# A two-layer mixing and feed-forward kernel on one core: first quantiser leaf filled by ScalarE, copies and Sinkhorn units in another order

## The chip, the core and the metric

One core of a Trainium2 chip runs the kernel. Its engines work side by side and meet through semaphores: TensorE (PE, with its weight loads PEld), VectorE (DVE), ScalarE (ACT), GpSimd (POOL) and SyncE (SP), which issues the DMAs. The metric is the device time of one execution in microseconds, as a median of several. The trace shown is of one execution, taken by the hardware profiler.

## The reference, cut to what matters

4096 rows of 512 floats pass through two residual layers.

```python
# layer 0: per row, four streams of 128
h = einsum(x, weights[condition])                 # a 32x32 matrix per batch entry
logits = rmsnorm(h) @ [W_res | W_pre | W_post].T
H_res = (1-g)*I + g*sinkhorn_log(logits_res, num_iters=50)   # a 4x4 matrix per row
y = (softmax(logits_pre) . streams(h)) @ W_branch
x = x + H_res . streams(h) + softmax(logits_post) * y
# layer 1: the weight is quantised once
cb = codebook / max(abs(codebook))                # 128 entries
idx = searchsorted((cb[:-1]+cb[1:])/2, (weight + lora)/scale)
w_eff = cb[idx]*scale + lora
u = x @ w_eff.T
out = x + layernorm(relu(u @ up_w)**2 @ down_w + top2sum(u @ gate_w) * (u @ fc1 @ expert @ fc2))
```

## The kernel before

The rows are worked off in four quarters of eight tiles of 128 rows, and each quarter in two groups of four tiles.

**Start-up.** VectorE makes the quantiser from the codebook: a search over seven levels leaves a short list of leaves (a lower bound and a value each, in `leaf`, their number in `cnt`). It builds two diagonal matrices (L1013, semaphore `diag_ok`), TensorE multiplies them by ones to spread the leaves over all partitions (N_LEAF, its 6th preparation product), and ScalarE copies them to `leaf`. VectorE then adds the low-rank part to the weight (L1026), normalises (L1030), sets `weff` to zero (L1032) and walks through the leaves in a loop (L1034 to L1042): one compare (`mask`) and one predicated copy of 2048 elements for each leaf. In this run the loop makes seven passes. Four more operations (L1044 to L1047) finish `weff`, on which TensorE waits with all folded weights. Meanwhile TensorE makes `sel`, the 32x32 matrices of each tile, by 2 x 16 selection products from a one-hot matrix (L1020), GpSimd spreads them (`bd`), and TensorE runs `layer0(0)`, which gives `h` and the logits. GpSimd turns the sums of squares into `rms` by a power, in two steps (L377 to L379). VectorE waits for that at the start of `first_logits(0)`, L1071, from which its Sinkhorn of quarter 0 follows: 50 iterations, in units of three, 16 units, with an `absorb` behind unit 7 for which ScalarE computes logarithms and exponentials.

**Quarter q, VectorE.** The mixing of the quarter's second four tiles is interleaved with one unit of quarter q+1's Sinkhorn each (`early`, four times; L1154 are the mixing steps). After the first of them stands `routing(q, 0)`, and then `add_routed(q, 0)` (L1260, adds the shared and the routed product of a tile), the softmaxes, the units up to 7, `absorb`, unit 8, `add_routed(q, 1)`, and so on to `add_routed(q, 7)`. ADV = 3 units are made ahead, before the quarter begins. The first two quarters are passes of a loop (L1326), the last two are written out.

**Quarter q, TensorE.** For each group: eight `up` products, then for each tile j a routed product (`routed`, into the bank RB) and eight shared ones (`shared`, L526 sb<-dn,rT). The fourth routed product stands inside the third shared one. The fourth shared product waits for `add_routed` of the second tile, which frees its bank; the transposes of the next group (L668) stand between its parts, the first of them behind its first eighth.

**Quarter q, ScalarE.** `rts` copies (L925) take RB over to SBUF and free it for the next routed product. Between them stand `squares` and `normalise` of finished tiles and `sink_absorb`, which waits for VectorE's `absorb`. ScalarE works in order, so what stands behind a waiting instruction waits too. Behind the `rts` copies come `parts`, the copies of the transposed rows, and GpSimd's `low_row` (L439) behind these. GpSimd also makes the sixth of the mixing that VectorE leaves out (`last_stream`, L455 to L466), `branch_input` (L400, L404), `inverse_deviation` and `finish`.

## Time and profile before

| | us |
|---|---|
| median of 3 runs | 824.74 (823.85 to 824.79) |
| the profiled execution | 822.52 |
| its span in the trace | 820.8 |
| busy: PE, DVE, POOL, ACT | 713.8, 628.3, 375.8, 288.0 |
| mean granted clock of TensorE | 0.939 of full speed |

The span is the time from the first to the last instruction of the execution; 1.7 us lie around it. A row of the timeline names the start, the duration, the engine, the line, what is written from what, and in brackets how long the engine had stood idle before and what released it. The mean granted clock says how much of the time TensorE ran at its higher level.

### The profile page before, as it was taken

How to read it: one execution, taken by the hardware profiler on the slowest of the kernel's cores; microseconds unless marked ns; L12 is line 12 of the kernel's file. 1: busy time of each engine (PE TensorE's matmuls, PEld its weight loads, DVE VectorE, ACT ScalarE, POOL GpSimd, SP SyncE). 2: the span in 40 equal slices, each digit the busy share in tenths (PEclk: the TensorE clock that was granted, in tenths of full speed). 3: DMA queues.
4: the chain of work that ended last, by engine and by line, in shares of the span. 5: the costliest groups of instructions: out<-in, count | busy, mean ns of one | idle time of the engine just before them, and what ended most of it. 6: DMA issues, size and time to landing. Idle time of an engine off the chain costs nothing.

```text
span 820.8 us, 12991 instructions
## 1 busy us (share of the span) xinstructions
PE 713.8 (87%) x2810; PEld 470.7 (57%) x2810; DVE 628.3 (77%) x3109; ACT 288.0 (35%) x571; POOL 375.8 (46%) x466
## 2 busy tenths in 40 slices
PE   5796989116895999999969999999799999999994
PEld 2773447105652676657645767566457656656751
DVE  7899999999999979687999697889996964800000
ACT  2161336113301453535214436252135225225421
POOL 3114347027203872249337731484368358434633
PEclk9997999656996999999989999999899999999998
DMA  8303015000003111011011110120001112000001
GB/s 240 119 2 102 0 47 185 0 0 2 0 2 97 46 34 32 2 39 65 0 64 65 39 39 0 39 65 1 13 2 51 40 38 65 1 13 14 27 13 38
DMA packets 20191, 33.71 MB, mean 41 GB/s; under 512 B 3976, under 2 KB 5128, under 8 KB 20128
## 3 DMA queue, kind: packets, MB, share of 16 engines
q1 hardware_dynamic: 20128, 33.06, 12.1%
q14 instruction: 46, 0.38, 0.2%
q8 instruction: 17, 0.28, 0.1%
HBM read 24.66 MB, written 8.39 MB: 40 GB/s over the span
## 4 chain that ended last, share of the span: by engine, by line
PE 47%; DVE 29%; issue 15%; POOL 4%; DVEq 2%; ACT 2%; DMA 0%; POOLq 0%; ACTq 0%
PE sb L526 20%; PE rb L526 11%; PE ub L526 9%; DVE x L1154 5%; PE tb L526 4%; DVE uv L1184 3%; DVE red L1183 3%; DVE uv L1179 3%; DVE red L1177 2%; DVE kt L1181 2%; DVE kt L1175 2%; PE ub L668 1%; DVEq L1191 1%; POOL z L425 1%; DVE lz L1127 1%
## 5 line engine op out<-in xcount | busy, mean ns | idle before, releaser
L526 PE MATMUL sb<-dn,rT 128*128 128x512 f32 x512 | 231.8, 597 | 4.5 <-DVE z L1260 4.5
L526 PEld LDWEIGHTS sb<-dn,rT 128*128 128x128 f32 x512 | 95.6, 191 | 102.1 <-issue 94.7
L1154 DVE SCALAR_TENSOR_TENSOR x<-h,coef,x 128x128 f32<-128x128 f32 x448 | 148.4, 383 | 0.7 <-issue 0.3
L361 POOL TENSOR_TENSOR held<-none 128x1 f32<-128x1 f32 x68 | 14.9, 219 | 269.5 <-ACT junk L884 189.4
L1260 DVE SCALAR_TENSOR_TENSOR z<-sb,rts 128x512 f32<-128x512 f32 x32 | 22.0, 686 | 99.5 <-issue 68.3
L1183 DVE TENSOR_REDUCE red<-kt 128x16 f32<-128x64 f32 (+1 forms) x356 | 82.2, 267 | 1.6 <-DVE red L1183 0.4
L439 POOL TENSOR_TENSOR x1T_lo<-hT,x1T_hi 128x512 fp32r<-128x512 f32 x32 | 46.7, 1460 | 77.6 <-ACT hT L764 77.6
L526 PE MATMUL ub<-x1T_hi,w_hi 128*128 128x512 f32 x256 | 72.9, 407 | 1.6 <-ACT rT L899 0.9
L1184 DVE RECIPROCAL uv<-red 128x16 f32<-128x16 f32 (+1 forms) x356 | 71.9, 239 | 1.2
L1179 DVE RECIPROCAL uv<-red 128x16 f32<-128x16 f32 (+1 forms) x356 | 72.0, 239 | 0.9 <-DVE red L1177 0.4
L526 PE MATMUL ub<-x1T_hi,w_lo 128*128 128x512 f32 x256 | 71.3, 401 | 0.0
L526 PE MATMUL ub<-x1T_lo,w_hi 128*128 128x512 f32 x256 | 70.7, 399 | 0.0
L1175 DVE TENSOR_TENSOR kt<-kb,uv 128x64 f32<-128x64 f32 (+1 forms) x356 | 66.0, 223 | 4.5 <-DVE uv L1184 2.7
L899 ACT ACTIVATE rT<-ub 128x512 f32<-128x512 f32 x64 | 38.0, 594 | 88.9 <-PE ub L526 88.9
L1181 DVE TENSOR_TENSOR kt<-kb,uv 128x64 f32<-128x64 f32 (+1 forms) x356 | 65.8, 221 | 0.4 <-DVE kt L1181 0.4
L1177 DVE TENSOR_REDUCE red<-kt 128x16 f32<-128x64 f32 (+1 forms) x356 | 64.2, 217 | 0.8 <-DVE red L1177 0.4
L526 PE MATMUL rb<-w_hi,x1T_hi 128*128 128x512 f32 x128 | 45.5, 480 | 21.3 <-ACT rts L925 16.8
L925 ACT ACTIVATE rts<-rb,rw 128x512 f32<-128x512 f32 x32 | 21.9, 683 | 100.4 <-PE rb L526 100.4
L526 PEld LDWEIGHTS ub<-x1T_hi,w_hi 128*128 128x128 f32 x256 | 46.8, 191 | 17.8 <-issue 3.3
L668 PE MATMUL ub<-ident,x 128*128 128x128 f32 x128 | 21.2, 293 | 40.5 <-DVE held L963 40.5
L526 PEld LDWEIGHTS ub<-x1T_hi,w_lo 128*128 128x128 f32 x256 | 49.6, 194 | 11.0
L526 PEld LDWEIGHTS ub<-x1T_lo,w_hi 128*128 128x128 f32 x256 | 49.3, 194 | 11.3 <-POOL x1T_lo L439 0.7
(196 smaller groups left out, 1247.1 us busy)
## 6 DMA issues: line engine op xcount, KB each, us to landing
xin<-in_x_dram SPq DMA_DIRECT2D x32, 256.0 KB, 4.5
x<-in_x_dram SPq DMA_DIRECT2D x32, 256.0 KB, 2.7
out_dram<-x SPq DMA_DIRECT2D x32, 256.0 KB, 2.0
dn<-in_L_ffn_up_w_dram SPq DMA_DIRECT2D x1, 2048.0 KB, 9.6
dn<-in_L_ffn_down_w_dram SPq DMA_DIRECT2D x1, 2048.0 KB, 10.6
h<-in_L_cond_weight_dram SPq DMA_DIRECT2D x1, 1024.0 KB, 8.4
z<-in_L_ffn_fc_w_dram SPq DMA_DIRECT2D x2, 512.0 KB, 7.2
rT<-in_L_cond_weights_dram SPq DMA_DIRECT2D x4, 64.0 KB, 4.3
```

The source lines that it names most:

```text
L439: pool.tensor_tensor(x1T[1][:, :, s], hT[:, t % 2, :, :], x1T[0][:, :, s], ALU.subtract).then_inc(lo_ok, 1)
L526: return nc.tensor.matmul(o, lhsT=l, rhs=r, start=start, stop=stop)
L668: i = nc.tensor.transpose(UB[j % 2][:, k * P:(k + 1) * P], x1[:, g * GT + j, k * P:(k + 1) * P], ident[:, :])
L899: nc.scalar.activation(rT[:, c, :], UB[c % 2][:, :], ACT.Relu).then_inc(U_ev, 1)
L1154: v.scalar_tensor_tensor(xs, src, c, xs, ALU.mult, ALU.add).then_inc(mix, 1)
L1175: return v.tensor_tensor(kt[:, t, :, :], kep[:, t, :, :], uv[:, 1, t, :].unsqueeze(2).to_broadcast(full), ALU.mult)
L1177: return v.tensor_reduce(red[:, 0, t, :], kt[:, t, :, :], AX.X, ALU.add)
L1179: return v.reciprocal(uv[:, 0, t, :], red[:, 0, t, :])
L1181: return v.tensor_tensor(kt[:, t, :, :], kep[:, t, :, :], uv[:, 0, t, :].unsqueeze(3).to_broadcast(full), ALU.mult)
L1183: return v.tensor_reduce(red[:, 1, t, :], kt[:, t, :, :].rearrange("p t i j -> p t j i"), AX.X, ALU.add)
L1184: return v.reciprocal(uv[:, 1, t, :], red[:, 1, t, :])
L1260: v.scalar_tensor_tensor(z[:, t % 4, :], SB[t % 2][:, :], 1.0, rts[:, t % 2, :], ALU.mult, ALU.add, accum_out=zsum[:, t % 4:t % 4 + 1]).th ...
```

## The change

**Start-up.** The condition is loaded second instead of sixth, and its one-hot matrix is made ahead of the tree search. The product that spreads the leaves moves behind the fourth of the selection products, its number becomes 6 instead of 5 and that of the transposed small weights 5. ScalarE fills `weff` with the value of leaf 0 (`filled`), VectorE waits for that instead of writing zeros, and its loop runs from leaf 1.

**ScalarE's order in a group.** The third `rts` copy moves ahead of `normalise` and `sink_absorb`, and each `normalise` moves behind the next `rts`.

**VectorE's order.** ADV becomes (0, 2, 3, 0): no unit ahead of quarter 0, two ahead of quarter 1, three ahead of quarter 2. What is not made ahead comes after `add_routed(q, 0)`, before `absorb`. The quarters are written out, without the loop.

```diff
-        N_LBT, N_DELTA, N_LEAF, N_WT, N_SEL = 0, 1, 5, 6, 7
+        N_LBT, N_DELTA, N_WT, N_LEAF, N_SEL = 0, 1, 5, 6, 7
...
-        ADV = 3
+        ADV = (0, 2, 3, 0)
...
             for half in range(2):
+                if half == 0:
+                    leaves = prep_bank(N_LEAF)
                 b = prep_bank(N_SEL + half)
                 for d in range(T // 2):
+                    if (half, d) == (0, LEAF_AT):
+                        pe.wait_ge(diag_ok, 2)
+                        mm(leaves[:, 0:2 * NCB], ones[:, :], diag.rearrange("p a b -> p (a b)"), True, True).then_inc(P_ps, 1)
...
+            act.wait_ge(P_ev, N_LEAF + 1)
+            copy(weff.rearrange("p o i -> p (o i)"), leaf[:, 1, 0:1].to_broadcast([P, KC * D])).then_inc(filled, 1)
...
-                        if j in (1, 2):
+                        if j == 1:
                             squares(q, t - 1)
-                            normalise(q, t - 1)
-                        if more and (g, j) == (0, 1):
-                            sink_absorb(q + 1)
+                        if j == 2:
+                            normalise(q, t - 2)
+                            if more and g == 0:
+                                sink_absorb(q + 1)
+                            squares(q, t - 1)
+                        if j == 3:
+                            normalise(q, t - 2)
...
-            dve.wait_ge(P_ev, N_LEAF + 1)
+            dve.wait_ge(P_ev, N_DELTA + KC)
             link(v.tensor_tensor(wnat, wnat, delta, ALU.add))
...
-            link(v.memset(wide[1], 0.0))
-
-            with dve.Fori(0, v.value_load(cnt[0:1, 0:1], min_val=1, max_val=NCB)) as j:
+            dve.wait_ge(P_ev, N_LEAF + 1)
+            dve.wait_ge(filled, 1)
+            hold()
+
+            with dve.Fori(1, v.value_load(cnt[0:1, 0:1], min_val=2, max_val=NCB)) as j:
...
-                early(ADV, GT)
-                routing(q, 0)
-                early(ADV + 1, GT + 1)
-                early(ADV + 2, GT + 2)
-                early(ADV + 3, GT + 3)
+                for t in range(GT):
+                    early(ADV[q] + t, GT + t)
+                    if t == 0:
+                        routing(q, 0)
                 add_routed(q, 0)
                 if more:
                     softmaxes(q + 1)
-                if more:
-                    units(q + 1, ADV + 4, ABSORB - ADV - 4)
+                    units(q + 1, ADV[q] + GT, ABSORB - ADV[q] - GT)
                     absorb(q + 1)
...
                 if prepares:
-                    units(q + 2, 0, 1)
-                    units(q + 2, 1, 1)
+                    units(q + 2, 0, 2)
                 add_routed(q, GT + 2)
                 if prepares:
-                    units(q + 2, 2, 1)
+                    units(q + 2, 2, ADV[q + 1] - 2)
                 add_routed(q, GT + 3)
...
-            units(1, 0, ADV)
-            with dve.Fori(0, NQ - 2) as q:
-                quarter(q, q % 2, True, True)
-            quarter(NQ - 2, (NQ - 2) % 2, True, False)
-            quarter(NQ - 1, (NQ - 1) % 2, False, False)
+            for q in range(NQ):
+                quarter(q, q % 2, q < NQ - 1, q < NQ - 2)
```

TensorE in the start-up stands like this before, from the last product of the low-rank part to the selection products (`xpre,ones` is the leaf product, `ident,ybr` the small weights, `uv,rT` the selection).

```order
L526 MATMUL ub<-gammab,betab 128x512 [waits P_ev]
L526 MATMUL ub<-xpre,ones 128x256 [waits P_ev,diag_ok]
L550 MATMUL sb<-ident,ybr 128x24 [waits P_ev,ld_wst]
L550 MATMUL sb<-ident,ybr 128x24 x3
L526 MATMUL sb<-uv,rT 128x32 [waits P_ev,onehot_ok,ld_cw]
L526 MATMUL sb<-uv,rT 128x32 x15
L526 MATMUL ub<-uv,rT 128x32 [waits P_ev]
```

And after, from the same product.

```order
L528 MATMUL ub<-gammab,betab 128x512 [waits P_ev]
L548 MATMUL ub<-ident,ybr 128x24 [waits P_ev,ld_wst]
L548 MATMUL ub<-ident,ybr 128x24 x3
L528 MATMUL sb<-uv,rT 128x32 [waits P_ev,onehot_ok,ld_cw]
L528 MATMUL sb<-uv,rT 128x32 x3
L528 MATMUL sb<-xpre,ones 128x256 [waits diag_ok]
L528 MATMUL sb<-uv,rT 128x32 x12
```

The wait for the diagonals now stands behind the small weights and four selection products.

ScalarE in the first group of a quarter stands like this before, from `normalise` of the first tile to the fourth `rts` copy (`z<-z,lnr` is `normalise`, `lns` and `kb` are `sink_absorb`, `nmean` and `junk` are `squares`).

```order
L891 ACTIVATE z<-z,lnr 128x512 [waits dev_ok]
L845 ISA
L846 ACTIVATE lns<-uv 128x64 [waits sk_ready]
L845 REGISTER_ALU
L846 ACTIVATE kb<-lz 128x128 [waits sk_ready]
L925 ACTIVATE rts<-rb,rw 128x512 [waits sh_rd,rt_ps]
L881 REGISTER_ALU
L882 ACTIVATE nmean<-zsum 128x1 [waits sh_rd]
L884 ACTIVATE junk,zsq<-z,nmean 128x512 [waits mean_ok]
L891 ACTIVATE z<-z,lnr 128x512 [waits dev_ok]
L925 ACTIVATE rts<-rb,rw 128x512 [waits sh_rd,rt_ps]
```

And after, from the third `rts` copy to the second `normalise`.

```order
L930 ACTIVATE rts<-rb,rw 128x512 [waits sh_rd,rt_ps]
L896 ACTIVATE z<-z,lnr 128x512 [waits dev_ok]
L850 ISA
L851 ACTIVATE lns<-uv 128x64 [waits sk_ready]
L850 REGISTER_ALU
L851 ACTIVATE kb<-lz 128x128 [waits sk_ready]
L886 REGISTER_ALU
L887 ACTIVATE nmean<-zsum 128x1 [waits sh_rd]
L889 ACTIVATE junk,zsq<-z,nmean 128x512 [waits mean_ok]
L930 ACTIVATE rts<-rb,rw 128x512 [waits sh_rd,rt_ps]
L896 ACTIVATE z<-z,lnr 128x512 [waits dev_ok]
```

The third `rts` copy has left the place behind `sink_absorb`; the fourth still stands behind it and behind `squares` of the second tile, which waits for `add_routed(q, 1)`.

VectorE ahead of the mixing of quarter 0 ends its units and enters the loop over quarters before.

```order
L1184 RECIPROCAL uv<-red 128x16 [waits sk] x2
L1326 UNCONDITIONAL_BRANCH
L1326 ISA
L963 MEMSET held 128x1 [waits ld_x14]
L1200 ISA
L1175 TENSOR_TENSOR kt<-kb,uv 128x128 [waits sk]
```

And after, where these rows follow the first iteration directly.

```order
L1193 TENSOR_REDUCE red<-kt 128x16 [waits sk] x2
L1194 RECIPROCAL uv<-red 128x16 [waits sk] x2
L972 MEMSET held 128x1 [waits ld_x14]
L1185 TENSOR_TENSOR kt<-kb,uv 128x128 [waits sk]
L1164 SCALAR_TENSOR_TENSOR x<-h,coef,x 128x128
```

The three units between the first iteration and the first interleaved mixing step are gone from here, and so is the branch.

## Rows read from the trace of the kernel before

**Rows 1.** The page: its head, and part 4, the chain by engine.

```profile
span 820.8 us, 12991 instructions
...
PE 47%; DVE 29%; issue 15%; POOL 4%; DVEq 2%; ACT 2%; DMA 0%; POOLq 0%; ACTq 0%
```

**Rows 2.** Timeline of VectorE, start-up (start, duration, instruction, idle before and releaser).

```profile
17.46 1.05 DVE L1020 TENSOR_SCALAR uv<-lzr,pidf 32x32 f32<-32x32 f32 x4
...
24.20 1.76 DVE L1032 MEMSET x<- 128x2048 f32 x1 [0.49 <-DVE x L1030]
27.14 0.17 DVE L1035 COPY cur<-prods 128x2 f32 x1 [1.18 <-issue]
...
58.98 2.29 DVE L1044 TENSOR_TENSOR x<-x 128x2048 f32<-128x2048 f32 x1
...
68.76 1.48 DVE L1071 TENSOR_TENSOR lg<-lgr,rms 128x192 f32<-128x192 f32 x1
```

**Rows 3.** Timeline of TensorE, start-up.

```profile
17.35 1.22 PE L526 MATMUL ub<-xpre,ones 128*128 128x256 f32 x2 [3.05 <-DVE xpre L1013]
...
68.33 5.57 PE L526 MATMUL ub<-x,z 128*128 128x512 f32 x8 [7.67 <-DVE x L1047]
73.74 3.60 PE L526 MATMUL sb<-x,z 128*128 128x512 f32 x8
```

**Rows 4.** Timeline of ScalarE, start-up.

```profile
14.34 0.60 ACT L778 ACTIVATE h<-ub 128x512 f32<-128x512 f32 x1 [1.11 <-PE ub L526]
```

**Rows 5.** Timeline of GpSimd, start-up.

```profile
59.10 3.52 POOL L379 TENSOR_TENSOR rms<-rms,mhalf 128x7 f32<-128x7 f32 x1
...
63.90 2.46 POOL L379 TENSOR_TENSOR rms<-rms,mhalf 128x1 f32<-128x1 f32 x1
...
145.36 0.56 POOL L379 TENSOR_TENSOR rms<-rms,mhalf 128x1 f32<-128x1 f32 x1
```

**Rows 6.** Timeline of TensorE, first groups of quarters 0, 1 and 2.

```profile
260.23 2.07 PE L526 MATMUL rb<-w_hi,x1T_hi 128*128 128x512 f32 x4 [5.68 <-ACT rts L925]
...
270.50 0.60 PE L668 MATMUL ub<-ident,x 128*128 128x128 f32 x4
...
426.83 2.08 PE L526 MATMUL rb<-w_hi,x1T_hi 128*128 128x512 f32 x4 [6.61 <-ACT rts L925]
...
437.41 0.60 PE L668 MATMUL ub<-ident,x 128*128 128x128 f32 x4
...
591.63 2.08 PE L526 MATMUL rb<-w_hi,x1T_hi 128*128 128x512 f32 x4 [4.55 <-ACT rts L925]
...
603.36 0.60 PE L668 MATMUL ub<-ident,x 128*128 128x128 f32 x4
```

**Rows 7.** Timeline of VectorE, first groups of quarters 0, 1 and 2.

```profile
264.83 0.69 DVE L1260 SCALAR_TENSOR_TENSOR z<-sb,rts 128x512 f32<-128x512 f32 x1
...
275.96 0.69 DVE L1260 SCALAR_TENSOR_TENSOR z<-sb,rts 128x512 f32<-128x512 f32 x1
...
374.25 0.06 DVE L963 MEMSET held<- 128x1 f32 x1 [2.41 <-issue]
...
431.44 0.69 DVE L1260 SCALAR_TENSOR_TENSOR z<-sb,rts 128x512 f32<-128x512 f32 x1
...
596.11 0.64 DVE L1260 SCALAR_TENSOR_TENSOR z<-sb,rts 128x512 f32<-128x512 f32 x1
```

**Rows 8.** VectorE's mixing steps grouped: quarter 0's third early, then quarter 2's second.

```profile
L1154 DVE SCALAR_TENSOR_TENSOR x<-h,coef,x 128x128 f32<-128x128 f32 x12 | 3.8, 315 | 0.0
...
L1154 DVE SCALAR_TENSOR_TENSOR x<-h,coef,x 128x128 f32<-128x128 f32 x12 | 6.1, 510 | 0.0
```

**Rows 9.** Timeline of GpSimd in quarter 0: `last_stream`, then `branch_input`.

```profile
195.02 1.04 POOL L455 TENSOR_TENSOR prods<-h,coef 128x512 f32<-128x512 f32 x1
...
268.01 1.91 POOL L400 TENSOR_TENSOR ybr<-h,coef 128x1024 f32<-128x1024 f32 x1
270.00 2.36 POOL L404 TENSOR_TENSOR xpre<-xpre,ybr 128x1024 f32<-128x1024 f32 x1
```

More of the change, by code:

```diff
@@ L194, in adaln_ffn @@
         weff_ok = sem("weff_ok")
+        filled = sem("filled")
         quant = sem("quant")
@@ L259, in adaln_ffn @@
         PARTS = ((0, 0), (1, 0), (0, 1))
+        LEAF_AT = 4
         GATES_AT = 2
@@ L271, in _ @@
             sp.dma_start(cb, codebook.rearrange("(o b) -> o b", o=1).to_broadcast([P, NCB])).then_inc(ld_cb, 16)
+            sp.dma_start(condi, cond.rearrange("(o b) -> o b", o=1).to_broadcast([P, SEQ])).then_inc(ld_cond, 16)
             sp.dma_start(lB, lora_B.rearrange("(o p) r -> p o r", p=P)).then_inc(ld_lora, 16)
@@ L275, in _ @@
             sp.dma_start(wnat, weight.rearrange("(o p) i -> p o i", p=P)).then_inc(ld_w, 16)
-            sp.dma_start(condi, cond.rearrange("(o b) -> o b", o=1).to_broadcast([P, SEQ])).then_inc(ld_cond, 16)
             for g in range(GB):
@@ L542, in _ @@
                 mm(b[:, :], lBT[:, o * P:(o + 1) * P], lA, True, True).then_inc(P_ps, 1)
-            pe.wait_ge(diag_ok, 2)
-            b = prep_bank(N_LEAF)
-            mm(b[:, 0:2 * NCB], ones[:, :], diag.rearrange("p a b -> p (a b)"), True, True).then_inc(P_ps, 1)
             pe.wait_ge(ld_wst, 48)
@@ L778, in _ @@
                 nc.scalar.activation(delta[:, o, :], PB[n % 4][:, :], ACT.Copy, scale=LORA).then_inc(P_ev, 1)
+            out_of(N_WT, wT[:, :, :].rearrange("p k n -> p (k n)"), PB[N_WT % 4][:, 0:KC * NH])
             out_of(N_LEAF, leaf.rearrange("p a b -> p (a b)"), PB[N_LEAF % 4][:, 0:2 * NCB])
-            out_of(N_WT, wT[:, :, :].rearrange("p k n -> p (k n)"), PB[N_WT % 4][:, 0:KC * NH])
+            act.wait_ge(P_ev, N_LEAF + 1)
+            copy(weff.rearrange("p o i -> p (o i)"), leaf[:, 1, 0:1].to_broadcast([P, KC * D])).then_inc(filled, 1)
             for half in range(2):
@@ L986, in _ @@
             link(v.tensor_scalar(thr[:, 0:NCB - 1], thr[:, 0:NCB - 1], 0.5, None, ALU.mult))
+            dve.wait_ge(ld_cond, 16)
+            link(v.tensor_copy(condf, condi))
+            for g in range(GB):
+                s = slice(T * g, T * g + T)
+                v.tensor_scalar(onehot[s, :], condf[s, g:SEQ:GB], pidf[s, 0:1], None, ALU.is_equal).then_inc(onehot_ok, 1)
             link(v.memset(lo, -FAR))
@@ L1013, in _ @@
                 v.tensor_scalar(diag[:, a, :], ident[:, :], col[:, a:a + 1], None, ALU.mult).then_inc(diag_ok, 1)
-            dve.wait_ge(ld_cond, 16)
-            link(v.tensor_copy(condf, condi))
-            for g in range(GB):
-                s = slice(T * g, T * g + T)
-                v.tensor_scalar(onehot[s, :], condf[s, g:SEQ:GB], pidf[s, 0:1], None, ALU.is_equal).then_inc(onehot_ok, 1)
             dve.wait_ge(scale_ok, 1)
             link(v.reciprocal(rscl, scl))
-            dve.wait_ge(P_ev, N_LEAF + 1)
+            dve.wait_ge(P_ev, N_DELTA + KC)
             link(v.tensor_tensor(wnat, wnat, delta, ALU.add))
@@ L1031, in _ @@
             wide = [a.rearrange("p o i -> p (o i)") for a in (nrm, weff, delta)]
-            link(v.memset(wide[1], 0.0))
-            with dve.Fori(0, v.value_load(cnt[0:1, 0:1], min_val=1, max_val=NCB)) as j:
+            dve.wait_ge(P_ev, N_LEAF + 1)
+            dve.wait_ge(filled, 1)
+            hold()
+            with dve.Fori(1, v.value_load(cnt[0:1, 0:1], min_val=2, max_val=NCB)) as j:
                 v.tensor_copy(cur[:, :], leaf[:, :, bass.ds(j, 1)].rearrange("p a b -> p (a b)")).then_inc(quant, 1)
-                dve.wait_ge(quant, 3 * j + 1)
+                dve.wait_ge(quant, 3 * j - 2)
                 v.tensor_scalar(mask, wide[0], cur[:, 0:1], None, ALU.is_gt).then_inc(quant, 1)
-                dve.wait_ge(quant, 3 * j + 2)
+                dve.wait_ge(quant, 3 * j - 1)
                 hold()
                 v.copy_predicated(wide[1], mask, cur[:, 1:2].to_broadcast([P, KC * D])).then_inc(quant, 1)
-                dve.wait_ge(quant, 3 * j + 3)
+                dve.wait_ge(quant, 3 * j)
                 hold()
```

## The prediction

> **What bounds the kernel now.** I read the chain of work first [rows 1]. TensorE holds 47% of it and VectorE 29%, so the bound changes hands, and each edit has to be priced in its own stretch. Three timelines then show where. In the start-up VectorE is the bound: TensorE stands idle for 7.67 us until `weff` is done at about 68.3 us [rows 3], and VectorE goes on without a gap to `first_logits(0)` at 68.76 [rows 2], on which all of quarter 0's Sinkhorn follows. From there to the end TensorE is nearly always busy, except for one wait in the first group of each of the quarters 0, 1 and 2: the fourth routed product waits for ScalarE's third `rts` copy, by 5.68, 6.61 and 4.55 us [rows 6]. That copy stands behind `sink_absorb`, which waits for VectorE. What comes next in the same place is the fourth shared product. It needs the second `add_routed`, which VectorE starts at 264.83, 431.44 and 596.11 [rows 7]. I use the first transposes of the next group as the marker of this place: 270.50, 437.41 and 603.36 [rows 6]. They come one eighth of a shared product, about 0.9 us, behind its start.
>
> **Start-up.** The removed pass: seven passes and the way to the next operation lie between 27.14 and 58.98 [rows 2], 31.84 us or 4.55 each. One pass less is -4.5 us. The removed zeros: they begin at 24.20 and take 1.76 [rows 2]. The tiny wait that stands there instead costs next to nothing, and the 1.18 us of loop entry behind them stays. With the leaves no longer waited for ahead of the low-rank sum I take -2.0, between 1.8 and 2.2. So `weff` is done 6.5 us earlier, at about 61.8.
>
> Is the fill hidden? Making the one-hot first (1.05 us and a cast ahead of it [rows 2]) moves the diagonals from about 17.3 [rows 3] to 18.6. The leaf product of 1.2 us ends near 19.9, its copy near 20.4. A copy of 512 elements takes ScalarE 0.60 us [rows 4], so 2048 take at most four of them, 2.4 us, which ends at 22.8. VectorE arrives at about 23.9, a little before the zeros began. The cover is 1.1 us of VectorE's normalising, and a fill slower than that costs the excess once. The selection products, of which four now run ahead of the leaves, end some 0.7 us earlier, and so do `bd`, `layer0(0)` and its sums of squares. The low-rank loads go out one DMA issue later, and the low-rank part has more than 3 us to spare: TensorE idled 3.05 us behind it [rows 3].
>
> What is late next is GpSimd's `rms`. Before, it took 3.52 and 2.46 us and ended at 66.36 [rows 5], 2.4 us ahead of its use. VectorE will now stand at `first_logits(0)` at 62.3. The first power ends near 61.9 (59.10 + 3.52 - 0.7). The second took 2.46 us while VectorE worked and 0.56 in quarter 1's run of the same operation [rows 5]. With VectorE silent I take the short one and 0.8 us for the two small operations ahead of it: `rms` is there at 63.3. So the start-up gains 68.76 - 63.3 = **5.45 us**. The bounds are 6.5 (`rms` no longer waited for) and 3.1 (both powers as slow as before, 65.7). TensorE's preparation and the `absorb` of quarter 0 shift by at least as much, so the mixing of quarter 0 and its first `up` products start 5.45 earlier.
>
> **Quarter 0.** The three units ahead go behind `add_routed(0, 0)`, so VectorE's work up to the second `add_routed` is the same in another order. TensorE's third and fourth routed products no longer wait, but they run into the fourth shared one, which waits for 264.83 + 0.69 plus whatever VectorE loses. It loses something: the first interleaved mixing now falls into the 15 us in which GpSimd makes `last_stream`, from 195.02 on [rows 9]. Where this happened before, twelve mixing steps took 6.1 us in place of 3.8 [rows 8], and the other three 0.4 more; I take 2.5 us, between none and 5.7 (the dearest tile, estimated at twice this row and a little more). The second `add_routed` then ends at 268.0, the marker is at 268.95 instead of 270.50: -1.55. TensorE has stood for long by then, since the other waits of this group are also gathered here, so I charge the low clock that follows idleness: behind 7.67 us of it eight records took 5.57 us, the next eight at the higher clock 3.60 [rows 3], 2.0 us. Net **+0.45**.
>
> **Quarter 1.** ADV is 2 instead of 3, so one unit more stands before `absorb`. Two units with one `add_routed` between take 275.96 - 264.83 = 11.13 us [rows 7], less 0.69 and halved 5.2 a unit: +5.2. The unit's former place, behind the sixth tile, gives nothing back, as VectorE waits there for TensorE's last product anyway. The loop's back edge does: the first interleaved mixing of quarter 1 begins behind 2.41 us in which VectorE waits for nothing that the profile shows [rows 7], and written out this goes. The second `add_routed` ends at 432.13 + 5.2 - 2.4 = 434.9, the marker is 435.85 against 437.41, -1.55, and 2.0 us of low clock come back for some 7 us of idleness: **+0.45**. If the 2.41 us stay: +2.9.
>
> **Quarter 2.** Its units stay where they were, only ScalarE's order helps. Without the 4.55 us and about 2.0 of low clock behind it [rows 3, 6], TensorE would reach the marker at 596.8. The second `add_routed` ends at 596.75 [rows 7], the marker follows at 597.7: -5.7. TensorE idles only a microsecond or two, and I add no low clock. What is late next is GpSimd: `branch_input`'s second stream, 1.91 + 2.36 us [rows 9], is released by the same `add_routed` and now stands ahead of the `low_row` copies, which before came behind it without meeting it. I charge 1.3 of its 4.3 us, between 0 and 4.3. Net **-4.4**. The last quarter has no such wait and keeps its length. The other moved `normalise` calls delay the output and reload of a tile by some microseconds, which nobody awaits so early.
>
> **The sum.** -5.45 + 0.45 + 0.45 - 4.4 = -8.95 us. Against the profiled execution, 822.52, this is 813.6; that execution lies 2.2 below the median of the runs, 824.74, and on this basis I predict **815.8 us**.
>
> **A rule against it.** Rows 8 show steps slowed but not stopped: twelve lose 2.3 us in all. The Trainium skill, "SBUF — State Buffer", section "SBUF: two separate sides", says that VectorE's instructions with two SBUF inputs and GpSimd's instructions lock a shared pair of ports for a whole instruction, and that the other one fully blocks. By that, each step of the first mixing of quarter 0 could wait out its neighbour; the trace agrees that they collide, and leaves open how often.
>
> **The rivals.**
> - *The steps collide every time* (the rule above). Each of fifteen steps waits half of a GpSimd instruction of up to 1.04 us [rows 9]: 7.8 in place of 2.5, so 821.1. Rows 8 speak against it.
> - *`rms` takes the start-up's gain.* Both powers stay slow, since they run while VectorE finishes `weff`: 3.1 instead of 5.45, so 818.2. For it: 3.52 us for seven columns. Against it: VectorE is silent during the second.
> - *More is hidden.* No loss to GpSimd in quarter 0 and no low clock behind the waits, since routed products have just run: quarters 0 and 1 give -3.1 in all in place of +0.9, and quarter 2 the whole -5.7: 810.5.
> - *ScalarE's order does nothing.* The fourth shared product waits in quarter 2 as long as the fourth routed one did: -4.4 falls away, 820.2. With the `rms` rival as well 822.6, which is no change. Against it stand 596.75 and 603.36, which lie 6.6 us apart.
> - *Slower: GpSimd holds VectorE up for a whole instruction at each step.* The place is the first mixing of quarter 0, behind which the second `add_routed` and with it TensorE wait, so each microsecond passes through to the end. Fifteen steps of 1.04 us are 15.6 in place of 2.5: 828.9. It ends above 826.4 from 0.88 us a step on, which would put the second `add_routed` of quarter 0 near 279 on the clock of before. Against it: `last_stream` is over some 15 us after 195.02, when part of these steps are still to come, and rows 8 show 0.2 us a step.
>
> **How the numbers follow.** Forecast 0.46, collision every time 0.08, `rms` 0.13, more hidden 0.13, ScalarE's order without effect 0.07, that with `rms` 0.06, held up by whole instructions 0.07. A measurement of this kernel can tell 0.2%, 1.6 us, from no change, so 823.1 is the edge. Faster: all but the last two, 0.87; the same 0.06; slower 0.07. The best ends of all terms together (-6.5 - 1.55 - 1.55 - 5.7) would give 809.4, the worst above 824. I leave out the slower case and the one without change, 0.13, and a little at the lower end: **810 to 821.5**.
>
> **What would show it.** The page after should have VectorE's loop with six passes, `weff` near 62 and `first_logits(0)` near 63.3, released by GpSimd. TensorE's wait for `rts` should be gone from the first groups, and in its place should stand waits of the fourth shared product for `add_routed`: 6 us or more in quarter 0, 7 in quarter 1, 1 to 2 in quarter 2. The 2.4 us ahead of quarter 1's mixing should be gone. I am wrong if `first_logits(0)` comes after 66, if the fill is waited for, if the wait in quarter 2 is longer than 4 us, or if TensorE stands at a new place in the second groups.

## The result and the profile after

The changed kernel takes 805.93 us (805.34 to 807.39, 5 runs) against 824.74 (823.85 to 828.05, 5 runs beside it): 0.9775 of the time before, interval 0.9753 to 0.9798. That is 9.9 us less than the predicted 815.8 and 4.1 us below the low end of the range. The sign was right, the sum was too small.

The profiled execution took 807.39 us. Its page, head and part 4, and the granted clock in the 40 slices:

```profile
span 805.6 us, 11719 instructions
...
PEclk9999988757996899999998999999999999999998
...
PE 47%; DVE 30%; issue 12%; POOL 6%; ACT 2%; DVEq 1%; DMA 1%; POOLq 0%; SPq 0%; ACTq 0%
```

"Issue", time in which an engine waits for nothing that the profile shows, fell from 15% to 12% of the chain [rows 1], and GpSimd's share rose from 4% to 6%. The start-up, first VectorE's timeline (start, duration, instruction, idle before and releaser):

```profile
52.25 2.29 DVE L1054 TENSOR_TENSOR x<-x 128x2048 f32<-128x2048 f32 x1
...
64.05 1.87 DVE L1081 TENSOR_TENSOR lg<-lgr,rms 128x192 f32<-128x192 f32 x1 [2.06 <-POOL rms L381]
...
115.72 0.29 DVE L1134 TENSOR_TENSOR lz<-lz,lns 128x128 f32<-128x128 f32 x1 [0.32 <-ACT lns L851]
```

then GpSimd's and TensorE's:

```profile
57.09 2.16 POOL L363 TENSOR_TENSOR held<-none 128x1 f32<-128x1 f32 x1 [22.08 <-ACT tb L812]
...
59.51 3.39 POOL L381 TENSOR_TENSOR rms<-rms,mhalf 128x7 f32<-128x7 f32 x1
...
63.30 0.55 POOL L381 TENSOR_TENSOR rms<-rms,mhalf 128x1 f32<-128x1 f32 x1
```

```profile
61.60 5.16 PE L528 MATMUL ub<-x,z 128*128 128x512 f32 x8 [2.50 <-DVE x L1057]
```

The end of the loop moved from 58.98 to 52.25 [rows 2], `weff` is done at 61.55, and TensorE's wait for it is 2.50 instead of 7.67 us [rows 3]. `first_logits(0)` comes at 64.05 instead of 68.76, held by GpSimd's `rms` for 2.06 us. The first groups of quarters 0, 1 and 2, TensorE:

```profile
261.13 2.07 PE L528 MATMUL sb<-dn,rT 128*128 128x512 f32 x2 [15.11 <-DVE z L1270]
263.00 1.06 PE L671 MATMUL ub<-ident,x 128*128 128x128 f32 x4
...
425.40 2.08 PE L528 MATMUL sb<-dn,rT 128*128 128x512 f32 x2 [4.90 <-DVE z L1270]
427.27 1.06 PE L671 MATMUL ub<-ident,x 128*128 128x128 f32 x4
...
585.97 1.12 PE L528 MATMUL sb<-dn,rT 128*128 128x512 f32 x2 [1.43 <-DVE z L1270]
586.93 0.60 PE L671 MATMUL ub<-ident,x 128*128 128x128 f32 x4
```

and the second `add_routed`, VectorE:

```profile
260.44 0.63 DVE L1270 SCALAR_TENSOR_TENSOR z<-sb,rts 128x512 f32<-128x512 f32 x1
...
424.70 0.64 DVE L1270 SCALAR_TENSOR_TENSOR z<-sb,rts 128x512 f32<-128x512 f32 x1
...
585.27 0.64 DVE L1270 SCALAR_TENSOR_TENSOR z<-sb,rts 128x512 f32<-128x512 f32 x1
```

No wait for `rts` is left [rows 6]. In its place stands the one that was forecast, of the fourth shared product for the second `add_routed` [rows 7]: 15.1, 4.9 and 1.4 us. In quarter 1 it is shorter than the forecast 7 us. The markers (first transposes of the next group) moved from 270.50, 437.41 and 603.36 to 263.00, 427.27 and 586.93.

What the first groups do not show is the second half of quarters 0 and 1. The view by stretches, four microseconds behind the gates' transposes (busy time of PE, PEld, DVE, ACT, POOL with counts, then the granted clock and the DMA), of the kernel before:

```profile
292.00:296.00 4.00, 3.65 (x16) 3.05 (x17) 2.43 (x20) 2.32 (x6) 3.60 (x6) 0.75 0.00 0
459.00:463.00 4.00, 3.72 (x16) 3.14 (x17) 2.51 (x21) 2.24 (x6) 3.60 (x6) 0.78 0.00 0
```

and of the changed kernel:

```profile
286.00:290.00 4.00, 3.66 (x20) 3.16 (x21) 2.44 (x21) 2.30 (x6) 3.60 (x6) 1.00 0.00 0
450.00:454.00 4.00, 3.63 (x20) 3.15 (x21) 2.41 (x21) 2.34 (x6) 3.60 (x6) 1.00 0.00 0
```

The same work, with the same short stand of TensorE ahead of it (0.9 us), ran partly at the lower of its two levels (1.2 and 2.4 GHz) before, and at the higher one after: a granted clock of 0.75 is half of the time at the lower one. Such a time is called a low stretch below. From the gates' transposes to the last `add_routed` of the quarter it took 78.78 us before (292.35 to 371.13) and 77.19 after (286.34 to 363.53); in quarter 1 78.75 and 77.18. That is 1.6 us in each, which no step of the prediction had, and which the change did not aim at: the stand ahead of it was left as it was.

### The profile page after: what moved, and what is told of

Read it like the earlier page. It is cut to its first block, busy times and chain, and to the rows that moved or that the text cites. A ratio compares the mean times of both kernels' runs of the same rounds, so it can differ in the third digit from the quotient of the medians.

```text
span 805.6 us, 11719 instructions
## 1 busy us (share of the span) xinstructions
PE 711.4 (88%) x2810; PEld 469.4 (58%) x2810; DVE 615.0 (76%) x3104; ACT 289.0 (36%) x572; POOL 373.7 (46%) x466
## 4 chain that ended last, share of the span: by engine, by line
PE 47%; DVE 30%; issue 12%; POOL 6%; ACT 2%; DVEq 1%; DMA 1%; POOLq 0%; SPq 0%; ACTq 0%
PE sb L528 19%; PE ub L528 10%; PE rb L528 10%; PE tb L528 6%; DVE uv L1194 5%; DVE red L1193 4%; DVE x L1164 4%; DVE uv L1189 4%; DVE red L1187 3%; DVE kt L1185 3%; DVE kt L1191 3%; PE ub L671 1%; POOL x1T_lo L441 1%; POOL ybr L402 1%; DVEq L1201 1%
## 5 line engine op out<-in xcount | busy, mean ns | idle before, releaser
L528 PE MATMUL ub<-x1T_hi,w_lo 128*128 128x512 f32 x256 | 69.3, 393 | 0.0
L528 PE MATMUL ub<-x1T_lo,w_hi 128*128 128x512 f32 x256 | 68.7, 390 | 0.5 <-POOL x1T_lo L441 0.5
L427 POOL TENSOR_TENSOR z<-z,gammab 128x512 f32<-128x512 f32 x32 | 44.3, 1384 | 46.0 <-ACT z L896 45.9
## 6 DMA issues: line engine op xcount, KB each, us to landing
dn<-in_L_ffn_down_w_dram SPq DMA_DIRECT2D x1, 2048.0 KB, 10.6
```

What stands on the lines that cost most here:

```text
L427: pool.tensor_tensor(z[:, s, :], z[:, s, :], gammab[:, :], ALU.mult).then_inc(fin_step, 1)
L528: return nc.tensor.matmul(o, lhsT=l, rhs=r, start=start, stop=stop)
```

## The experiments

All kernels compute the whole of the reference. The runs of the kernel before beside them have medians of 823.0 to 825.3; the ratios are to those. In the fences of this section, rows of a timeline read as above.

| kernel | us, median (range) | ratio to before, interval |
|---|---|---|
| start-up alone | 817.41 (815.43 to 821.25) | 0.9916, 0.9891 to 0.9941 |
| ScalarE's order alone | 814.73 (812.50 to 818.00) | 0.9889, 0.9857 to 0.9921 |
| VectorE's order alone | 823.34 (822.47 to 828.13) | 1.0004, 0.9983 to 1.0025 |
| VectorE's loop written out | 821.02 (818.54 to 824.48) | 0.9969, 0.9949 to 0.9989 |
| start-up and ScalarE's order | 806.57 (806.11 to 811.08) | 0.9793, 0.9764 to 0.9823 |
| the changed kernel | 805.93 (805.34 to 807.39) | 0.9775, 0.9753 to 0.9798 |

**The parts, one at a time.** Each of the first four kernels is the kernel before with one part of the diff.

Start-up alone: 

> Only the start-up edits: the condition loaded early, the one-hot matrix first, the leaf product behind four selection products, the fill by ScalarE, five compares instead of six behind it; VectorE's and ScalarE's order in the quarters as before. Theory A (the gains of the places add up): the start-up is worth what it was worth in the changed kernel, 5.2 us at the first up product, and nothing later changes: 819.5 us against 824.7, with TensorE's waits for rts of 5.7, 6.6 and 4.6 us still there. Rival B (a start-up gain is partly lost again because VectorE's Sinkhorn meets GpSimd's work elsewhere): 821 to 823. Rival C (TensorE's low clock in the second groups of quarters 0 and 1 belongs to the phase of its waits, and a shift of all alike leaves it): 819.5 with the granted clock near 0.7 after the gates' transposes, as before.

ScalarE's order alone: 

> Only ScalarE's order in a group: the third rts copy ahead of normalise and sink_absorb, each normalise behind the next rts. VectorE keeps three units ahead and its loop, so the second add_routed should stand where it stood (264.8, 431.4, 596.1). Theory A: TensorE then waits for the second add_routed instead of rts, the next group's first transposes come near 266.5, 433.1 and 597.7 instead of 270.5, 437.4 and 603.4, which is 4.0 + 4.3 + 5.7 = 14 us: 811 us. Rival B (most of the gain of the changed kernel came from VectorE's written-out and reordered units): about 4.7 us, 820. Rival C (the low-clock stretches of the second groups go as soon as the wait for rts goes): 3 us more than theory A, 808, with the granted clock at 1.0 after the gates' transposes in quarters 0 and 1.

VectorE's order alone: 

> Only VectorE's order: ADV (0, 2, 3, 0) and the quarters written out; ScalarE's order and the start-up as before. Theory A: in quarter 0 the same work stands ahead of absorb in another order, nothing changes but the first mixing meeting GpSimd (0 to +2.5); in quarter 1 absorb comes 5.2 - 2.4 = 2.8 us later and the wait for the third rts grows by as much, 9.4 instead of 6.6: 825 to 830 us, slower. Rival B (VectorE's written-out units are what made the changed kernel fast): 818 or less.

The loop alone:

```diff
-            with dve.Fori(0, NQ - 2) as q:
-                quarter(q, q % 2, True, True)
-            quarter(NQ - 2, (NQ - 2) % 2, True, False)
-            quarter(NQ - 1, (NQ - 1) % 2, False, False)
+            for q in range(NQ):
+                quarter(q, q % 2, q < NQ - 1, q < NQ - 2)
```

> Only the loop over the first two quarters on VectorE is written out, three units ahead as before, same order. Theory A: the 2.41 us ahead of quarter 1's first interleaved mixing go, the second add_routed of quarter 1 and with it the rts wait there come 2.4 us earlier: 822.3 us; the other quarters stay. Rival B (register work of the loop slows VectorE's units throughout): each of some 45 units gains a few tenths of a us, and the second add_routed comes earlier in quarters 0 and 1 both: 819 or less. If the 2.41 us stay (they were something else than the back edge): 824.7.

The start-up is worth 6.0 us against 823.37, a little more than theory A's 5.2, and the waits for `rts` stay (7.5, 6.7 and 4.1 us), as does the low clock behind the gates' transposes. ScalarE's order is worth 8.6, between theory A's 14 and rival B's 4.7. VectorE's order by itself leaves the median where it was: neither rival B's 818 nor theory A's 825 came true. TensorE does wait for `rts` far longer in quarter 0,

```profile
262.92 2.07 PE L526 MATMUL rb<-w_hi,x1T_hi 128*128 128x512 f32 x4 [18.35 <-ACT rts L925]
```

but in one wait, where the kernel before has 4.49 us for the first `add_routed` and 5.68 for `rts`. In the profiled execution the way to the markers is 3.0 and 2.0 us longer in quarters 0 and 1, and 1.6 us come back in each, as the low stretch of the second groups is gone there too (77.2 us from the gates' transposes to the last `add_routed`). That execution took 825.22, 2.7 us more than the profiled one of before; why the medians agree is not shown. The loop written out gives 2.4 us, as theory A had it: the wait for `rts` in quarter 1 is 4.03 instead of 6.61. With ScalarE's order alone TensorE waits as theory A had it, for VectorE:

```profile
269.74 2.08 PE L526 MATMUL sb<-dn,rT 128*128 128x512 f32 x2 [4.95 <-DVE z L1264]
...
433.49 2.08 PE L526 MATMUL sb<-dn,rT 128*128 128x512 f32 x2 [4.20 <-DVE z L1264]
...
595.03 1.12 PE L526 MATMUL sb<-dn,rT 128*128 128x512 f32 x2 [1.80 <-DVE z L1264]
```

Up to the markers its first groups are 3.1, 3.4 and 5.6 us shorter; 1.8 us of that is lost again behind each of the first two markers and 1.2 behind the third, where the low clock and the late second group now stand. The low stretch behind the gates' transposes is gone too, 77.2 us from there to the last `add_routed`. Rival C took this for an effect of the wait for `rts`; but with VectorE's order alone the stretch is gone while that wait stands, and in the next kernel one comes up without it.

**Is VectorE's order needed?** 

> The changed kernel without VectorE's order: three units ahead, the loop over the first two quarters, but the start-up and ScalarE's order as changed. Theory A (the pieces of the timeline add up, as the lengths from marker to marker did in the four runs before): start-up as in the changed kernel, the first group of quarters 0 and 1 0.8 us shorter each than in the changed kernel (94.3 and 62.9 instead of 95.1 and 63.7), quarter 2 0.4 us longer: 805 us, about 1 us faster than the changed kernel or equal. Rival B (VectorE's order is needed once ScalarE's order is changed): 808 us or more, with longer waits of the fourth shared product than 5.0, 4.2 and 1.8 us.

It is not: 806.57 lies within the changed kernel's runs (805.34 to 807.39), and the two intervals overlap. Theory A's 805 was 1.6 us too low, but rival B's 808 and its longer waits did not come (2.1, 4.2 and 1.5 us). From quarter 0's first transposes to the last `add_routed` the two profiles take 626.8 and 626.7 us. The profile without VectorE's order has a low stretch behind the gates' transposes of quarter 2 (granted clock 0.74 from 607 to 611 us, 56.7 us to the last `add_routed` instead of 55.1), which the changed kernel does not have. Without it the way would be some 625.2 us, an estimate from these lengths, so VectorE's order gains nothing here and may cost a little.

**Why runs of one kernel differ by several us.** In the profiled run of ScalarE's order alone the mixing of quarter 0 began 4.2 us later than before, though nothing ahead of it had been changed. The row is VectorE's first sum in `absorb(0)`:

```profile
124.19 1.31 DVE L1128 TENSOR_TENSOR lz<-lz,lns 128x128 f32<-128x128 f32 x1 [3.88 <-ACT lns L846]
```

ScalarE makes that logarithm behind all copies of the folded weights, and these come as TensorE delivers them: its granted clock was 0.86 between 100 and 150 us there, and 1.00 in the trace of before, where the wait was 0.32 us. So the logarithm goes ahead of the last two of the copied pairs (`LNS_AT` is 2):

```diff
+                if n == len(SPLIT) - LNS_AT:
+                    sink_lns(0)
                 act.wait_ge(P_ps, use + 1)
...
-            sink_absorb(0)
+            sink(0, 5, kep, lz[:, :, :, :], ACT.Exp)
```

> ScalarE's order in a group as in the run with that alone, and in the start-up the logarithm for quarter 0's absorb goes ahead of the last two pairs of folded copies instead of behind them all. In that run VectorE's absorb(0) waited 3.88 us for the logarithm, since the folded copies came late (TensorE's clock was 0.86 between 100 and 150 us), and in the trace of before 0.32 us (clock 1.00). Theory A (this wait is what makes the runs of one kernel spread and the medians move): absorb(0) waits under 0.6 us whatever the clock, the first transposes come near 173 instead of 177.3, and the runs lie within 2 us of 812.5 instead of 812.5 to 818.0. Rival B (the spread comes from elsewhere, and ScalarE only holds the folded copies up): the same median, 814.7, and the same spread.

```profile
120.56 0.29 DVE L1134 TENSOR_TENSOR lz<-lz,lns 128x128 f32<-128x128 f32 x1 [0.32 <-ACT lns L847]
```

The runs lie between 810.47 and 814.19 instead of 812.50 and 818.00, and the median is 2.1 us lower: theory A, in part. In the profiled run the granted clock was 0.97 from 100 to 150 us, so its short wait alone would prove little. The other profiles say more. In eleven of them the logarithm stands behind all the copies. The wait was 0.32 us in the four whose granted clock was 1.00 from 75 us to there, and 0.32 (the changed kernel), 0.67, 1.42, 1.62, 2.29, 2.37 and 3.88 in the seven with a low stretch. In the three kernels with the logarithm ahead it was 0.32. The row shows a second gain that nobody had expected: the sum takes 0.29 us, and so does the next one, where the kernel before has 1.15 and 2.03, since GpSimd's low halves of the folded weights and the `branch_input` behind them come later and no longer stand beside them. The rest of the spread, 3.7 us, comes from elsewhere.

**Who holds `rms`?**

```diff
-                t = slice(QT - 1, QT) if last else slice(0, QT - 1)
-                pool.wait_ge(T_ev, end - (0 if last else 2))
+                t = slice(QT - 2, QT) if last else slice(0, QT - 2)
+                pool.wait_ge(T_ev, end - (0 if last else 4))
```

> The changed kernel with GpSimd's rms split six and two instead of seven and one. In the changed kernel the first of GpSimd's operations for seven tiles took 2.16 us and ended within 0.01 us of the end of VectorE's operation on weff, and the power behind it 3.39 us across VectorE's last one; first_logits(0) waited 2.06 us for the second power. Theory A (GpSimd stands while VectorE's operations with two inputs run, so what matters is how much is left at their end, 61.5): the six are done ahead, the last two are released at 60.1, stand till 61.5 and take 1.0 to 1.3 us more: first_logits(0) at 62.7 instead of 64.05, 804.6 us. Rival B (powers on GpSimd are slow by themselves there, 2.5 to 3.5 us each): 64 or later, 806 or more.

```profile
60.51 1.21 POOL L363 TENSOR_TENSOR held<-none 128x1 f32<-128x1 f32 x1
61.70 0.19 POOL L379 TENSOR_SCALAR rms<-mss 128x2 f32<-128x2 f32 x1
61.97 0.69 POOL L381 TENSOR_TENSOR rms<-rms,mhalf 128x2 f32<-128x2 f32 x1
```

The mechanism is theory A's: an operation on one element per partition stands until 61.72, where VectorE's last one on `weff` ends at 61.67, and what follows is short. In the changed kernel the two ends are 59.25 and 59.19. `first_logits(0)` came at 62.86. But the split is not needed for that: in the kernel of start-up and ScalarE's order, without it, the first of these operations came 0.8 us earlier than in the changed kernel, stood 0.68 us instead of 2.16, and `first_logits(0)` came at 62.60. And the time did not fall to theory A's 804.6, it is 806.78. The 1.2 us were lost at once:

```profile
62.86 1.88 DVE L1081 TENSOR_TENSOR lg<-lgr,rms 128x192 f32<-128x192 f32 x1 [0.74 <-POOL rms L381]
...
114.81 1.32 DVE L1134 TENSOR_TENSOR lz<-lz,lns 128x128 f32<-128x128 f32 x1 [0.67 <-ACT lns L851]
116.16 2.03 DVE L1137 TENSOR_TENSOR lz<-lz,lns 128x128 f32<-128x128 f32 x1
```

`absorb(0)` waits 0.35 us longer for its logarithm, and its two sums take 3.35 us in place of 2.17.

**Is the second `add_routed` what is left?** If so, it should go earlier on VectorE, ahead of units that have time (`c` is the next unit, `mid` is 2, 2 and 1 in quarters 0, 1 and 2; in quarter 0 ScalarE's `sink_absorb` goes behind the copies of the transposed rows, for which its loop over quarters is written out; what that alone does was not run).

```diff
-                    units(q + 1, ADV[q] + GT, ABSORB - ADV[q] - GT)
-                    absorb(q + 1)
-                sinkhorn(8, 1)
-                add_routed(q, 1)
+                    units(q + 1, c, mid)
+                if q < 2:
+                    add_routed(q, 1)
+                if more:
+                    units(q + 1, c + mid, ABSORB - c - mid)
+                    absorb(q + 1)
+                if q >= 2:
+                    add_routed(q, 1)
+                sinkhorn(8, 1)
```

> The changed kernel with the second add_routed moved forward on VectorE: in quarters 0 and 1 behind two units and ahead of the rest and of absorb, in quarter 2 directly behind absorb, ahead of unit 8. ScalarE's quarters are written out, and in quarter 0 its sink_absorb stands behind the copies of the transposed rows. Theory A (what is left in the first groups is the fourth shared product's wait for the second add_routed, 15.1, 4.9 and 1.4 us, and VectorE has room for it behind: it stands idle 22 us in the second group of quarter 0): those waits fall under 1 us, with them the low clock behind them, and 14 to 21 us go: 785 to 792 us. Rival B (VectorE becomes the bound in the second group: routing(q,1), first_logits(q+2) or the mixing ahead come no earlier): TensorE's waits turn up again there, 796 to 801. Rival C (ScalarE's absorb, now later in quarter 0, holds VectorE's units up by as much as is gained): 803 to 806.

794.03 (791.83 to 798.09), ratio 0.9626 (0.9593 to 0.9658): 12 us less than the changed kernel, and the three waits are gone, but a new one has come up in quarter 0, on ScalarE and behind it on TensorE:

```profile
278.58 0.20 ACT L888 ACTIVATE nmean<-zsum 128x1 f32<-128x1 f32 x1 [14.75 <-DVE z L1271]
```

```profile
280.17 2.07 PE L529 MATMUL ub<-x1T_hi,w_hi 128*128 128x512 f32 x4 [10.65 <-ACT rT L905]
```

The time lies between theory A's 785 to 792 and rival B's 796 to 801, and what holds it is not what rival B named: ScalarE stands at the third tile's sum of squares, for which the third `add_routed` is missing, and the relu of the next product stands behind it. So this one, the fourth and the second group's `routing` went forward too in quarter 0, and beside it a kernel with the logarithm and the split as well.

> The run with the second add_routed moved forward, and on VectorE in quarter 0 also the third one ahead of absorb, the fourth behind unit 8 and routing of the second group behind unit 10. In that run TensorE waited 10.65 us for a relu of the second up product, since ScalarE stood at the sum of squares of the third tile, which VectorE's third add_routed released at 278.5. Theory A (VectorE still has room behind): this wait goes, with the low clock behind it (272 to 288), and nothing of its size takes its place: 12 us less than 794.0, 782 us. Rival B (VectorE is the bound now, routing, last or the mixing ahead come no earlier): TensorE waits for routing or for add_routed of the fifth tile, and only 3 to 6 us go: 789.

> As the run beside it, with the logarithm for quarter 0's absorb ahead of the last two folded copies on ScalarE, and GpSimd's rms split six and two. Theory A (both of these help only together: the split brings first_logits(0) to 62.8, and the start-up's folded copies took that back in the run with the split alone, where absorb(0) waited 0.67 us and the sum behind it ran 1.0 us longer; the logarithm ahead takes this away and makes the runs agree): 1.2 us less than the other kernel's fastest run, and a spread under 2.5 us: about 780. Rival B (the logarithm ahead only moves the wait to the folded copies): the same median as the other kernel, the same spread of some 6 us.

783.39 (782.00 to 786.08), and with both 781.24 (780.78 to 781.30). The wait was worth 10.6 us, and theory A holds in both, 1.2 to 1.4 us above its 782 and 780. In the second kernel `first_logits(0)` starts at 62.68 and `absorb(0)`'s sums take 0.29 us each; its five runs lie within 0.5 us. Quarter 0 keeps a low stretch behind its gates' transposes.

**What makes TensorE stand ahead of the gates' transposes?** ScalarE's `normalise` of the third tile, which waits for GpSimd. The timeline of ScalarE, then of TensorE, before:

```profile
289.86 0.82 ACT L891 ACTIVATE z<-z,lnr 128x512 f32<-128x512 f32 x1 [4.45 <-POOL lnr L416]
```

```profile
292.35 1.06 PE L526 MATMUL rb<-ident,hT 16*128 16x16 f32 x8 [0.91 <-ACT hT L764]
```

```diff
-                        if (g, c) == (1, 1):
+                        if (g, c) == (1, 2):
                             normalise(q, 2)
```

In the kernel before: 

> The kernel before with one line moved: in the second group ScalarE's normalise of the third tile stands behind the third up product's relu, square and the gates' copy instead of behind the second's. In the trace of before that normalise waited for GpSimd until 289.86, and the gates' copy, behind it, made TensorE wait 0.91, 0.96 and 0.95 us in the three quarters; behind the first two of these waits TensorE's clock was low (0.75 and 0.66 in the four microseconds after) and the way from there to the last add_routed of the quarter took 78.78 us instead of 77.2. Theory A (it is this wait behind which the clock fell): the waits go and the two low stretches with them, 3 x 0.95 + 2 x 1.6 = 6 us: 818 us against 824. Rival B (the fall belongs to the longer wait of the first group, some 25 us ahead, and comes anyway): 2.8 us, 821, with the granted clock still under 0.8 behind the gates' transposes. Rival C (the wait only moves): 823 to 824.

In the fastest: 

> The fastest kernel so far (781.2 us) with the same line moved: there the gates' transposes waited 0.94, 0.97 and 0.98 us, and only quarter 0 has a low stretch behind it (0.81 and 0.76 in 268 to 276). Theory A: 3 x 0.95 + 1.6 = 4.5 us less, 776.8. Rival B: 2.9 us less, 778.3, with the low stretch still there. Rival C: 780 to 781.

The kernel before with this one line moved takes 817.04 (815.01 to 820.61), ratio 0.9913 (0.9879 to 0.9947). The wait is gone, and so is the low clock in the same place:

```profile
293.35 1.06 PE L526 MATMUL rb<-ident,hT 16*128 16x16 f32 x8
```

```profile
292.00:296.00 4.00, 4.00 (x22) 3.19 (x21) 1.43 (x9) 2.80 (x6) 3.92 (x2) 1.00 0.00 0
458.00:462.00 4.00, 4.00 (x24) 3.42 (x24) 3.24 (x20) 2.20 (x6) 3.69 (x7) 1.00 0.00 0
```

From there to the last `add_routed` it takes 77.16 us instead of 78.78, with the wait of the first group as long as before (5.94 and 6.64 us). That is theory A's time and its signs. One kernel alone would show little, since the changed one has the stand and no low stretch. Over all fourteen profiles the stand, 0.91 to 1.00 us long, comes in 35 second groups, and a low stretch behind 11 of them. The other 21 second groups, the fourteen of the last quarter and seven in three kernels, have no stand, and none has a low stretch. So the stand is needed for it and does not suffice.

With the same line the fastest kernel takes **777.96 us** (776.60 to 779.42), 0.9441 of the time before (0.9413 to 0.9469), 28 us below the changed kernel. That is 3.3 us less than without it, between theory A's 4.5 and rival B's 2.9. The low stretch of quarter 0 is gone (granted clock 1.00 from 266 to 278 us), but the way from the gates' transposes to the last `add_routed` stays at 78.9 us. In its place TensorE waits for ScalarE's copy, which stands behind exponentials that wait for VectorE:

```profile
328.48 1.20 PE L530 MATMUL rb<-w_hi,x1T_hi 128*128 128x512 f32 x4 [1.56 <-ACT rts L937]
```

## Why the prediction missed

Measured between marks of the two profiles: `T` is the start of quarter 0's first transposes (173.13, 167.91), `M` the marker of a quarter, `G` the gates' transposes of its second group, `L` the start of its last `add_routed`.

| step | forecast | measured |
|---|---|---|
| start-up, up to T | -5.45 | -5.22 |
| quarter 0: T to M | -1.55 | -2.28 |
| M to G (low clock) | +2.0 | +1.49 |
| G to L | 0 | -1.59 |
| quarter 1: L to M | -1.55 | -2.54 |
| M to G (low clock) | +2.0 | +1.23 |
| G to L | 0 | -1.57 |
| quarter 2: L to M | -5.7 | -5.95 |
| M to G (GpSimd) | +1.3 | +1.22 |
| last quarter | 0 | 0 |
| sum | -8.95 | -15.2 |

The forecast's low clock of 2.0 us stands wholly in the rows from M to G. Of the measured one 0.9 us lies ahead of M: the first eighth of the shared product, up to its transposes, took 1.87 us in quarters 0 and 1 and 0.96 in quarter 2.

**The start-up** held, in what comes late next and, with some luck, in size. The fill was not waited for. `rms` ended 0.6 us later than the 63.3 forecast: its second power took the short 0.55 us, but GpSimd's operation ahead of the first one stood 2.16 us, from 57.09 to 59.25, while VectorE worked on `weff` from 56.90 to 59.19. The Trainium skill, "SBUF — State Buffer", section "SBUF: two separate sides", says that a VectorE instruction with two SBUF inputs and a GpSimd one that reads SBUF share a pair of ports, that whichever starts first has it for the whole instruction, and that the other blocks; the trace agrees here. `absorb(0)` then gave half a microsecond back, which the forecast did not have, above all as its first sum took 0.29 us in place of 1.15.

**Quarters 0 and 1 are the steps that failed, "Net +0.45" in both.** They measured -2.4 and -2.9. Two terms of each were mis-sized:

- *The low clock of the second group was put at nothing.* The opening reading has TensorE nearly always busy but for one wait in each first group, and passes over the stands of 0.91 to 0.96 us in the second groups. The forecast charged 2.0 us for a low stretch that the change would bring behind the first wait and did not look for one that it could take away. That one, behind the gates' transposes, was in the trace of before all along, and 1.6 us in each quarter went with it. This part is luck as far as the runs show: the changed kernel keeps the stand ahead of it (0.93 us), and behind such a stand the low stretch came 11 times in 35. Why it stays away here is open. The charge itself was nearly right: with the 0.9 us ahead of the marker the first stretch cost 2.4 and 2.2 us.
- *VectorE was less late than forecast.* Up to the second `add_routed` it lost 0.83 us in quarter 0 (forecast 2.5) and 0.86 in quarter 1 (forecast 2.8). The two terms named were nearly right: the fifteen steps beside `last_stream` took 9.44 us in place of 7.10, where 2.5 us were charged, and the back edge gave 2.38, where 2.4 were taken. What was missed is `absorb`. In quarter 1 before, its two sums stand beside GpSimd's `finish`:

```profile
423.88 0.58 DVE L1124 TENSOR_TENSOR lz<-lz,lns 128x128 f32<-128x128 f32 x1 [0.32 <-ACT lns L846]
424.49 1.37 DVE L1127 TENSOR_TENSOR lz<-lz,lns 128x128 f32<-128x128 f32 x1
```

  and after, where GpSimd stands idle:

```profile
418.66 0.29 DVE L1134 TENSOR_TENSOR lz<-lz,lns 128x128 f32<-128x128 f32 x1 [0.32 <-ACT lns L851]
418.98 0.29 DVE L1137 TENSOR_TENSOR lz<-lz,lns 128x128 f32<-128x128 f32 x1
```

  That is 1.4 us, in quarter 0 as well (1.97 and 0.58 us for the two sums); in quarter 2, where the place did not change, they took 2.3 us before and after. The added unit of quarter 1 cost 4.8 us where 5.2 were taken. This is also why TensorE's wait in quarter 1 is 4.9 us and not 7.

Of the 9.9 us by which the forecast was off, VectorE's lateness in the two quarters makes up 3.6, the second low stretch 3.2 and the basis, below, 3.7; the other terms take about half a microsecond back.

**Quarter 2** came out as forecast, -4.7 for -4.4, and with the late engine named: rows of 0.27 and 0.49 us in which the second group's first products wait for ScalarE and GpSimd.

**The rivals.** "More is hidden" (810.5) was the nearest, and right in that quarters 0 and 1 gained, but its reason was not: the low clock behind the first wait did come (1.06 us for four transposes at 263.00, against 0.60 in the next group of them), and GpSimd did slow the steps. "The steps collide every time" (821.1): of the fifteen steps two took some 1.07 us and three some 0.62; the other ten took no more than 0.34. That `rms` takes the start-up's gain (818.2) came true for 0.6 us of it: the second power was short, and what came late was the small operation ahead of the first. ScalarE's order did what it says, and nothing held VectorE for whole instructions at each step (828.9).

**The basis.** The last 3.7 us lie outside the steps. I added 2.2 us for the way from the profiled execution of before to the median of its runs; after, the profiled execution lies 1.5 us above the median. The experiments show one source of such differences, `absorb(0)` behind folded weights that a low clock delays, with 0.32 to 3.88 us of wait. It does not tell these two executions apart, as both waited 0.32 us, though the granted clock of the one after was 0.82 from 100 to 125 us. So where these 3.7 us come from stays open.

## What to carry to other kernels

Where one wait is removed, read the granted clock through the whole stage and in the kernel before too: a stand of 0.9 us with low clock behind it cost 2.5 us, beside waits of 5.7 and 6.6 us that were being removed. And what went by itself can come back: the same stand had the low clock behind it in one kernel and not in the next. Price each operation that moves against what stands beside it at the old place as well as at the new one. And where an engine that works in order holds a short operation that another engine's chain awaits, the remedy can be a line of order: the whole change was worth 19 us, and further moves, nearly all of this kind, another 28.

## What the runs showed of the hardware

- The same products behind a stand of TensorE of 0.9 us ran at the low clock in two quarters of the kernel before (0.75 and 0.78 in four microseconds), and at the high one in its third quarter and in all three of the changed kernel. The start-up alone shows it in all three quarters (78.8 us from G to L in the first two, 56.7 instead of 55.1 in the third). In all, 11 of 35 such stands were followed by it, and none of the 21 second groups without a stand has it.
- A GpSimd operation on 128x1 elements took 2.16 us beside VectorE's work on `weff`, and 0.19 us without it; it ended 0.06 us behind the VectorE operation that had started first. VectorE's 128x128 sums took 1.37 us beside GpSimd and 0.29 alone.
- Executions of one kernel differ by up to 6 us without a change in the work (822.2 to 827.9 before). In part this comes from a short ScalarE operation that VectorE awaits and that stands behind TensorE's folded weights: the wait for it was 0.32 us in four profiles at the higher clock and up to 3.88 in seven with a low stretch ahead. With it moved ahead, and `rms` split, the five runs of the kernel of 781.24 lay within 0.5 us; with one more line moved the spread was 2.8 us, whose cause stays open.
